# A two-layer transformer block on eight cores: the edge of the relative-position scores zeroed in the probabilities by GpSimd, in place of a mask matmul per key score

### What is the reference?

```python
def _relative_shift(pos_score):
    B, Hh, S1, S2 = pos_score.shape
    padded = jnp.concatenate([jnp.zeros((B, Hh, S1, 1), pos_score.dtype), pos_score], axis=-1)
    padded = padded.reshape(B, Hh, S2 + 1, S1)
    return padded[:, :, 1:].reshape(B, Hh, S1, S2)

content = jnp.einsum('bihd,bjhd->bhij', q + u_bias, k)
pos = jnp.einsum('bihd,jhd->bhij', q + v_bias, p)
pos = _relative_shift(pos)
attn = jax.nn.softmax((content + pos) * scale, axis=-1)
head = jnp.einsum('bhij,bjhd->bihd', attn, v).reshape(B, S, Dm)
...
```

### Which lines change?

The mask matmul is taken out of each key score, and the last position matmul of the block closes the accumulation instead. The mask matmul of the row scores stays. The edge cells of `prob` are set to 0.0 behind the exponential by one GpSimd operation per block of keys, over four heads and the 128 or 129 columns in which the block's edge lies. The value matmuls of a block wait for this operation (`edge_cut`) in place of the exponential. GpSimd's program gets a new order: the cut of block 0 stands behind the preparation of the next set, ahead of that set's last remainder; those of blocks 1 and 2 stand ahead of the second and fourth weight remainder of the set, and that of block 3 stands last.

```diff
             def key_scores(g, jb, h):
                 ...
-                position(dst[:, j0:S], S, slice(j0, S))
-                start = max(j0 - 1, 0)
-                mm(dst[:, start:j0 + P], identb[:, :], mask_edge[:, P + 2 - (j0 + P - start):P + 2], start=False, stop=True,
-                   skip_group_check=True)
+                position(dst[:, j0:S], S, slice(j0, S), last=True)
                 dia = expdiag_bank[:, 0:P]
                 ...
             def weigh_values(g, jb):
 
-                pe.wait_ge(exp_used, UNITS * g + GH * (jb + 1))
+                pe.wait_ge(edge_cut, NB * g + jb + 1)
 ...
                     full(n, h)
                     if h:
                         rest(n, h - 1)
-                rest(n, GH - 1)
-
-            def weights(n):
-                for c in range(n * WEIGHTS_PER_SET, (n + 1) * WEIGHTS_PER_SET):
-                    hi, lo = weight_part(c)
-                    g.wait_ge(weight_hi, c + 1)
-                    nc.gpsimd.tensor_tensor(lo, ring[c % RING][:, :], hi, ALU.subtract).then_inc(weight_lo, 1)
+
+            def cut_edge(n, jb):
+
+                g.wait_ge(exp_used, UNITS * n + GH * (jb + 1))
+                start, end = max(jb * P - 1, 0), (jb + 1) * P
+                near = prob[jb % 2][:, :, start:end]
+                nc.gpsimd.affine_select(near, near, [[0, GH], [1, end - start]], ALU.not_equal, 0.0,
+                                        base=start - jb * P + 1, channel_multiplier=-1).then_inc(edge_cut, 1)
+
+            def weight(c):
+                hi, lo = weight_part(c)
+                g.wait_ge(weight_hi, c + 1)
+                nc.gpsimd.tensor_tensor(lo, ring[c % RING][:, :], hi, ALU.subtract).then_inc(weight_lo, 1)
 ...
             for n in range(SETS):
                 if n + 1 < SETS:
                     prepare(n + 1)
+                cut_edge(n, 0)
+                if n + 1 < SETS:
+                    rest(n + 1, GH - 1)
                 else:
                     edge_values(1)
-                weights(n)
+                for i in range(WEIGHTS_PER_SET):
+                    if i in (1, 3):
+                        cut_edge(n, (i + 1) // 2)
+                    weight(n * WEIGHTS_PER_SET + i)
                 if n == 1:
                     edge_values(0)
+                cut_edge(n, NB - 1)
```

More of the change, by code:

```diff
@@ L559, in build @@
         exp_ready, exp_picked, exp_used = sem("exp_ready"), sem("exp_picked"), sem("exp_used")
-        pv_done = sem("pv_done")
+        pv_done, edge_cut = sem("pv_done"), sem("edge_cut")
         gate_larger = sem("gate_larger")
```

### What did one profiled run look like?

The page is one execution under the profiler, slowest core; times in us unless marked ns, Lnnn a source line. Parts: engine busy times, 40 slices in busy tenths (PEclk is TensorE's granted clock), DMA queues, the critical chain, the costliest instruction groups (busy, mean ns, idle before and its releaser), DMA issues.

```text
span 358.0 us, 5749 instructions; the slowest of 8 cores (350.8 to 358.0 us)
## 1 busy us (share of the span) xinstructions
PE 315.7 (88%) x2253; PEld 175.8 (49%) x2253; DVE 239.9 (67%) x593; ACT 152.3 (43%) x299; POOL 83.6 (23%) x83
## 2 busy tenths in 40 slices
PE   2758989999999999997979999999894598888793
PEld 1354546664576457655545444444342254433453
DVE  3776999776886788636525776888844567854443
ACT  2762004335433443443513768778040056657120
POOL 7616507325622663231450000000100000000010
PEclk9985999999999999999989899999998879999998
DMA  7545600103002201120100050000123300000001
GB/s 179 201 146 120 164 0 2 31 31 89 4 29 59 62 0 31 60 59 3 29 2 0 0 226 13 1 2 0 59 92 102 73 0 3 2 0 3 0 0 31
DMA packets 8694, 17.06 MB, mean 48 GB/s; under 512 B 1177, under 2 KB 4513, under 8 KB 8170
## 3 DMA queue, kind: packets, MB, share of 16 engines
q1 hardware_dynamic: 8666, 16.68, 16.2%
HBM read 14.63 MB, written 2.05 MB: 47 GB/s over the span
## 4 chain that ended last, share of the span: by engine, by line
PE 68%; DVE 16%; ACT 6%; DMA 4%; issue 3%; SPq 1%; DVEq 0%; ACTq 0%
PE bank L647 14%; PE bank L672 4%; PE bank L651 4%; PE bank L609 3%; PE bank L1433 3%; PE bank L1421 3%; PE bank L1230 2%; PE bank L1232 2%; DVE row_max L745 2%; PE bank L1231 2%; DVE row_max L1476 2%; PE bank L1404 2%; PE bank L613 2%; PE bank L590 2%; PE bank L223 2%
## 5 line engine op out<-in xcount | busy, mean ns | idle before, releaser
L1027 ACT ACTIVATE prob<-bank 128x512 f32<-128x512 f32 x64 | 38.2, 598 | 77.3 <-DVE bank L773 76.9
L647 PE MATMUL bank<-a_lo,pe_hi 128*128 128x128 bf16 (+3 forms) x176 | 46.3, 263 | 0.0
L647 PE MATMUL bank<-a_hi,pe_hi 128*128 128x128 bf16 (+3 forms) x176 | 45.6, 264 | 0.0
L647 PE MATMUL bank<-a_hi,pe_lo 128*128 128x128 bf16 (+3 forms) x176 | 45.5, 263 | 0.0
L745 DVE TENSOR_REDUCE row_max<-bank 128x1 f32<-128x512 f32 x64 | 44.0, 688 | 1.7
L1578 ACT ACTIVATE prob<-bank 128x512 f32<-128x512 f32 (+3 forms) x64 | 26.0, 437 | 36.9 <-PE bank L1422 36.2
L1476 DVE TENSOR_REDUCE row_max<-bank 128x1 f32<-128x128 f32 (+1 forms) x64 | 27.5, 483 | 19.5 <-PE bank L1405 19.1
L1182 DVE TENSOR_TENSOR hid_lo<-hid,hid_hi 128x512 bf16<-128x512 f32 x40 | 27.5, 690 | 10.0 <-ACT hid_hi L1203 9.5
L1210 ACT ACTIVATE hid<-bank,up_b 128x512 f32<-128x512 f32 x40 | 26.8, 694 | 14.3 <-PE bank L1232 14.3
L773 DVE COPY_PREDICATED bank<-pick,bank 128x128 f32<-128x128 uint32 x64 | 18.6, 291 | 20.4 <-PE bank L647 20.0
L223 PE MATMUL bank<-pe_hi,identb 128*128 128x512 bf16 x119 | 29.5, 392 | 0.0
(11 more groups left out here) (297 smaller groups left out, 720.5 us busy)
## 6 DMA issues: line engine op xcount, KB each, us to landing
ring<-in_up_w SPq DMA_DIRECT2D x10, 256.0 KB, 2.7
ring<-in_down_w SPq DMA_DIRECT2D x10, 256.0 KB, 2.6
w_all<-w_d SPq DMA_DIRECT2D x2, 1024.0 KB, 7.7
q_d<-part_q SPq DMA_DIRECT2D x6, 128.0 KB, 2.0
k_d<-part_k SPq DMA_DIRECT2D x6, 128.0 KB, 1.7
late<-in_late SPq DMA_DIRECT2D x1, 740.0 KB
qs<-q_d SPq DMA_DIRECT2D x2, 288.0 KB
ks<-k_d SPq DMA_DIRECT2D x2, 288.0 KB
```

The lines of the kernel that those rows point to most:

```text
L647: product = mm(out_ap, pe_part[:, table + j0:table + j0 + P], a_part[par][:, h, cols], start=False, stop=last and i == 2, skip_group_check ...
L1027: nc.scalar.activation(prob[jb % 2][:, h, :], exp_bank[u % 2][:, :], ACT.Exp, scale=SCALE).then_inc(exp_used, 1)
```

### How fast was the old version?

| what | value |
|---|---|
| time, median of 3 runs | 359.3 us (358.63 to 360.37) |
| profiled execution: time, span of its slowest core | 359.9 us, 358.0 us |
| TensorE busy | 315.7 us, 88% of the span |
| VectorE busy | 239.9 us, 67% |
| ScalarE busy | 152.3 us, 43% |
| GpSimd busy | 83.6 us, 23% |
| mean granted TensorE clock of the slowest core | 0.953 |
| chain that ended last | TensorE 68%, VectorE 16%, ScalarE 6% |

### Did it help?

Change in run time: +1.1%.

| kernel | time, median | span of the profiled execution's slowest core | ratio to before |
|---|---|---|---|
| before | 359.92 us | 358.0 us | 1 |
| changed | 363.59 us | 361.9 us | 1.0106 (95%: 1.0074 to 1.0138) |

A forecast was written before the change was run, and what follows sets the result against it. The prediction took TensorE to set the pace in the first layer's attention, with VectorE waiting for it. Its terms, -3.6 + 6.6 + 1.3 + 0.5 = +4.8 us, gave 364.1 us, range 360.0 to 368.5.

The forecast's parts named there:

- The main cause: First layer's attention, sets 0 to 2: block 0's cut comes late on GpSimd and TensorE stands, 6.6 us in all.
- a cast behind the fifth exponential: Sets 0 to 2: head 2's remainder, ahead of block 0's cut on GpSimd, was said to wait for this cast.
- The size of these waits: Block 0, sets 0 to 2: with a cut of 1.2 us, TensorE stands 2.2 us in each set.
- The gain on TensorE: First layer's key scores: 64 mask products removed, each holding up TensorE 0.056 us, give 3.6 us back at most.
- The last block of the last set: Set 3: value matmuls start at 182.10, but the cut would end near 183.4, costing 1.3 us.
- The allowance of 0.5 us for other late cuts: Added for cuts nearly late elsewhere, as at the start of set 2 and block 2 of set 3.
- other durations of the cut: Whole kernel: a cut of 0.8 us would make it about 362 us, one of 2 us about 369.
- its four places: Cuts said to have no room: block 0 in sets 0 to 2 (6.6 us), last block of set 3 (1.3 us).
- The strongest way to the other side: TensorE would soon wait for VectorE's maxima anyway, absorbing stalls: 357.0 us; chance of faster by over 0.5%: 0.10.

### Why was the prediction right, and where its terms were off?

The prediction was 364.1 us, 4.8 us more than 359.3; measured were 363.59 us, about 3.8 us more than before (359.92). The main cause that it named is the one that the runs show; four of its terms had other sizes, and one of its readings of a wait was wrong.

**The main cause: GpSimd comes too late to the cut of the first key block (block 0).** The prediction held that in the first three of the four sets of heads this cut stands behind the remainder of head 2 in GpSimd's program, so that TensorE must stand still ahead of the value matmuls. It does, for 1.58, 1.58 and 1.86 us. With that cut alone moved two operations ahead, and all else as changed, the waits were gone and the kernel took 359.88 us instead of 363.59, a ratio to before of 1.0018 instead of 1.0106. That is 3.2 to 3.7 us, most or all of what the change had cost. The exponentials that these cuts need had been ready for 4.6 to 4.9 us each time.

**What held the cut up was GpSimd's own work, not the cast.** The prediction let the remainder of head 2 wait for a cast behind the fifth exponential. In the rows that it cites the cast is over at 96.80 us and the remainder starts at 97.19 with no wait for it, right behind GpSimd's sum for head 3 (95.96, 1.27 us). The changed kernel has the same in its second set: a wait of 2.83 us for the cast of head 0, then five operations without a gap, 5.8 us, and then the cut. Only in the third set is there a wait for the cast of head 2, of 0.23 us. The time that the prediction took from the rows was right, so its sum did not suffer. Its sum has a slip of 0.1 us: 98.35 and 1.2 us give 99.55, not 99.65, which makes each wait 2.1 us.

**The size of these waits was over-estimated, by the duration of a cut.** The prediction priced a cut at 1.2 us, after a 128x512 subtraction of 1.16 us, and forecast 2.2 us for each wait, 6.6 us in all. The cut takes 0.64 us for 512 elements. The stretches of the first layer in which the three waits lie grew by 1.44, 1.56 and 1.82 us, 4.8 in all; 3 x 0.55 us of shorter cuts makes up most of the gap. The subtraction reads two tensors and the cut one. The Trainium skill, in "GPSIMD Engine Reference", section 4.1 (Engine selection), says that element by element operations with two inputs run about twice as slowly on GpSimd as on VectorE, and that those with one input run at roughly line rate. By that rule the trace agrees: 0.64 us with one input, 1.1 to 1.3 us with two, where VectorE takes 0.68 to 0.69 us for two inputs of 128x512. No run here changes the number of inputs alone.

**The gain on TensorE was over-estimated.** The prediction took 64 x 0.056 = 3.6 us. With the masks taken out and no cuts put in, the first layer's attention, without the one stretch in which the clock falls, was 2.6 us shorter. In the changed kernel 1.85 us were left in the ten stretches that have neither a new wait nor a slower VectorE. What a quicker TensorE gains ahead of a wait for GpSimd is lost in the wait: the stretches with the three waits are equal to 0.1 us with and without masks. The distance between two starts was nearly the right price for a mask, far from the 0.22 us that a row shows and that would have made 14 us of the 64; with the masks put back into the changed kernel it took 366.86 us, only 3.3 us more.

**The last block of the last set cost 0.7 us and not 1.3.** The wait went from 1.02 us for the exponential to 1.84 us for the cut. Again it is the cut's duration.

**The allowance of 0.5 us for other late cuts was near in size and wrong in reason.** It was meant for the start of the third set and the third block of the last one. There the value matmuls do start 0.05 us behind a cut's end, but against the kernel without masks and cuts this costs less than 0.1 us each. Instead VectorE got slower in the last set, and TensorE waits for it there. Where a cut or the edge values run beside them, VectorE's gate operations take 0.68, 0.45 and 0.65 us instead of 0.36, 0.35 and 0.56; in the stretch behind, a product of two tensors of 128x128 takes 0.75 us beside a cut instead of 0.28. The two stretches grew by 0.40 and 0.36 us. With the edge values moved away the second gate operation was back at 0.34 us and the first, beside the cut, stayed at 0.68; without cuts the product took 0.28 us. The Trainium skill, in "GPSIMD Engine Reference", section 8 (Key points), says that GpSimd shares its SBUF interfaces with VectorE, with contention for VectorE's instructions in a two-port mode or with two SBUF inputs. The trace agrees as to the overlap, and the product has two SBUF inputs; which mode the gate operations were in, no run here shows.

**The terms as measured.** -1.85 for the masks, +4.8 for block 0, +0.7 for the last block, +0.76 for VectorE: +4.4 us in the first layer's attention, against +3.8 us in the time, whose interval (2.7 to 5.0) holds it. The rest of the kernel varies from core to core by about 6 us, so the gap between the two is not to be explained. The terms missed in opposite ways, 2.4 us too much for the waits and 1.75 us too much for the gain, so that the sum came nearer than its terms is in part luck. What the prediction gave for other durations of the cut does not follow from its four places: they make 362.5 us of a cut of 0.8 us (it said about 362) and 367.3 us of one of 2 us (it said about 369).

**The strongest way to the other side did not happen.** It held that TensorE would have waited for VectorE anyway, so that the stalls would be absorbed, for 357.0 us. Behind each of the three waits VectorE stood idle for 2.8 to 2.9 us until TensorE's next row scores, and the waits were lost whole: without them the three stretches are 1.67, 1.67 and 1.93 us shorter.

**What the clock did to the answer.** It had no place in the prediction. In the last set TensorE pauses for 1.9 to 2.5 us, until VectorE's gates are done, and behind that pause its granted clock falls to half on some cores, which lengthens one stretch by 1.3 to 1.6 us. In the change's own outcome it plays no visible part: with eight matmuls put into that pause the stretch was even on all cores and the time the same, 363.59 us. But it hides what the idea is worth. With the cut moved alone the kernel was no faster than before (ratio 1.0018); with the cut moved and the pause filled it took 358.42 us (0.9972, 0.9940 to 1.0004), which may be a gain of 0.3% and isn't certain. The kernel before was not measured with the pause filled.

### What carries over to other kernels?

When work is handed to an engine with much idle time, ask where in that engine's program it will stand, and what the instructions ahead of it wait for: an engine busy 23% of the span made the busiest one wait, because its instructions run in the order of its program and five of them, 5.8 us without a gap, stood ahead of the new one. For each consumer, put the earliest time of its input beside the end of the instructions ahead of the new one; here that showed the four late places in sixteen, ahead of any run. Look, too, at what the neighbour that shares work with the new instruction does beside it: here TensorE lost 0.8 us in waits for a VectorE that had become slower. Price an instruction by a row with as many inputs, and price a matmul that others follow by the distance of starts.

### What did the runs show of the hardware?

- The granted clock of TensorE fell from 1.00 to 0.50 (2.4 to 1.2 GHz) behind a pause of 1.9 to 2.5 us (between 0.3 us ahead of its end and 1.4 us behind it), and on some cores only: 1 of 8 before, 2 of 8 in the changed kernel, 6 of 8 with the masks put back into it, all 8 with the first cut moved and all 8 without masks and cuts. That lasted up to 3.4 us and cost 1.3 to 1.6 us. Eight matmuls of 128x512 in the pause kept it at 1.00 on all cores in both kernels that had them. Why the same pause makes the clock fall on one core and not on another stays open here.
- GpSimd's select over 128x512 took 0.64 us, and 0.77 us where VectorE worked in SBUF beside it; over 128x516 it took 0.65 us, and 0.72 to 1.01 us there.
- VectorE's 128x384 operation with a scalar took 0.36 us alone and 0.68 us beside GpSimd's select; its product of two tensors of 128x128 took 0.28 us alone and 0.75 us beside it.
